# Four chained products with one matrix in three sweeps: a diagonal's second yield turned together with the next row's sums, weights loaded first, zero products on TensorE, ten load slots

### Which function is being tuned?

```python
def layer0(x, A, weights, bias):          # K = 3
    out = x @ weights[0]
    T_prev, T_curr = x, A @ x
    out = out + T_curr @ weights[1]
    for k in (2, 3):
        T_next = 2.0 * (A @ T_curr) - T_prev
        out = out + T_next @ weights[k]
        T_prev, T_curr = T_curr, T_next
    return out + bias

def layer1(x, A):
    Ax = A @ x
    return 1.0 - 0.1 * x - 0.01 * jnp.sum(x * Ax, axis=1, keepdims=True)

x = layernorm(x + layer0(x, adj, weights, bias))
x = layernorm(x + layer1(x, adj))
```

### Which lines change?

- The second yield of row r's diagonal is no longer turned by itself. It is put into the other half of the partitions of `turn_in`, and the transposes of row r+1's sums turn both. Only the last two rows of the first sweep (together) and the last row of the third keep transposes of their own for it.
- The two halves of a row's sums are added before the turn: ScalarE copies one half out of PSUM, and VectorE adds the other half to it. After the turn VectorE has one operation where it had two.
- In the first sweep the turn of a row's sums is placed at step 2 of the next row, where it was at step 1. GpSimd does the second yield's operand ahead of the next row's stage.
- The two loads of the weights are issued on the queue of the block loads, ahead of them; before, ScalarE issued them.
- TensorE multiplies zeros (bfloat16, 128 columns, into `spare`, with nothing read from them): 50 times at the start, and 10, 10 and 24 times between the first and the second sweep.
- The ring has ten slots. `again_in` goes, and the weights lie in the tile `sq`.

```diff
-SLOTS = 9
+SLOTS = 10
...
-        turn_at = min(1, needs)
+        turn_at = min(2, needs)
         row = Row(DOWN, r, items, rows[-1] if rows else None, turn_at=turn_at, post_at=turn_at, again_at=turn_at + 1)
         if 0 < r < nb - 1:
-            row.late_at(rows[-1], turn_at + 3, turn_at + 3, turn_at + 4)
+            row.carry_at = turn_at + 3
...
-        at = items.index(before[4]) + 1
-        row.late_at(rows[-1], at, at, min(at + 1, len(items)))
+        row.carry_at = items.index(before[4]) + 1
...
-        again_in = sb("again_in", [P, 2, wide])
...
-        w_all = sb("w_all", [P, 4, feat])
+        w_all = sq[:, 0]
...
         def _(sp):
+            for part in (low, high):
+                sp.dma_start(w_all[part], weights).then_inc(s_weights, 16)
             for b in p.loads:
...
-            for part in (low, high):
-                act.dma_start(w_all[part], weights).then_inc(s_weights, 16)
...
-                place = row.sums.gather % 2
                 act.wait_ge(*ended(row))
-                if place_free(row.sums):
-                    act.wait_ge(*place_free(row.sums))
-                if row.sweep == UP2:
-                    act.activation(turn_in[:, place, :], acc[:, row.place, :], ACT.Copy).then_inc(s_turn_a, 1)
-                else:
-                    act.activation(turn_in[low, place, :], acc[low, row.place, :], ACT.Copy).then_inc(s_turn_a, 1)
+                if place_free(row.sums.turn):
+                    act.wait_ge(*place_free(row.sums.turn))
+                part = slice(0, P) if row.sweep == UP2 else low
+                act.activation(turn_in[part, row.sums.place, :], acc[part, row.place, :], ACT.Copy).then_inc(s_turn_a, 1)
+
+            def gather_again(row, part=high):
+
+                act.wait_ge(s_again, row.agains)
+                if place_free(row.again_turn):
+                    act.wait_ge(*place_free(row.again_turn))
+                act.activation(turn_in[part, row.again_turn % 2, :], side[low, side_of(row), :], ACT.Copy
+                               ).then_inc(s_again_a, 1)
 
...
-            def late(row):
-                act.wait_ge(s_again, row.agains)
-                act.activation(again_in[low, row.place, :], side[low, side_of(row), :], ACT.Copy).then_inc(s_again_in, 1)
-                act.activation(again_in[high, row.place, :], acc[high, row.place, :], ACT.Copy).then_inc(s_again_in, 1)
...
             gather(p.down[-1])
+            gather_again(p.down[-2], low)
             for g in range(2):
                 round_half(p.up[0].items[0], g)
-            late(p.down[-2])
-            late(p.down[-1])
+            gather_again(p.down[-1])
             round_v1(nb - 1)
...
             for r in range(nb + 1):
+                if r >= 1:
+                    pool.wait_ge(s_taken, p.down[r - 1].yielded)
+                    nc.gpsimd.tensor_copy(operand[:, r - 1, :, 0, 1, :], h[:, (r - 1) % 2]).then_inc(s_v2_high, 1)
+                    pool.wait_ge(s_v2_high, r)
+                    nc.gpsimd.tensor_tensor(operand[:, r - 1, :, 1, 1, :], h[:, (r - 1) % 2], operand[:, r - 1, :, 0, 1, :],
+                                            ALU.subtract).then_inc(s_v2, 1)
                 if r < nb:
                     pool.wait_ge(s_x_act, nb + r + 1)
                     pool.wait_ge(s_x_dve, nb + r + 1)
                     if r >= 2:
-                        pool.wait_ge(s_taken, p.down[r - 2].again_turn + 1)
+                        pool.wait_ge(s_taken, p.down[r - 2].finished)
...
+            def idle(count):
+
+
+                for _ in range(count):
+                    nc.tensor.matmul(spare[:, 0, 0:P], zero[:], zero[:], start=True, stop=False,
+                                     skip_group_check=True)
...
+            def transpose(turn):
+                bank = free_bank(turn)
+                for t in range(tiles):
+                    last = nc.tensor.transpose(turned[:, bank, t, :], turn_in[:, turn % 2, t * P:(t + 1) * P], unit[:])
+                last.then_inc(s_turned, 1)
+
             def turn(row):
-                place, bank = row.sums.gather % 2, free_bank(row.sums.turn)
-                pe.wait_ge(s_turn_a, row.sums.gather + 1)
-                if row.items and row.sweep != UP2:
-                    pe.wait_ge(s_turn_d, row.sums.side + 1)
-                for t in range(tiles):
-                    last = nc.tensor.transpose(turned[:, bank, t, :], turn_in[:, place, t * P:(t + 1) * P], unit[:])
-                last.then_inc(s_turned, 1)
+
+                if row.sums.summed:
+                    pe.wait_ge(s_turn_d, row.sums.summed)
+                else:
+                    pe.wait_ge(s_turn_a, row.sums.gathered)
+                if row.carried:
+                    pe.wait_ge(s_again_in, row.carried.agains)
+                transpose(row.sums.turn)
 
             def turn_group(j):
-                sums = p.groups[j]
-                bank = free_bank(sums.turn)
-                pe.wait_ge(s_turn_a, sums.gather + 1)
-                for t in range(tiles):
-                    last = nc.tensor.transpose(turned[:, bank, t, :], turn_in[:, sums.gather % 2, t * P:(t + 1) * P],
-                                               unit[:])
-                last.then_inc(s_turned, 1)
+                pe.wait_ge(s_turn_a, p.groups[j].gathered)
+                transpose(p.groups[j].turn)
+
+            def turn_again(row):
+
+                pe.wait_ge(s_again_in, row.agains)
+                transpose(row.again_turn)
 
...
-            def turn_again(row):
-                bank = free_bank(row.again_turn)
-                pe.wait_ge(s_again_in, 2 * row.agains)
-                for t in range(tiles):
-                    last = nc.tensor.transpose(turned[:, bank, t, :], again_in[:, row.place, t * P:(t + 1) * P],
-                                               unit[:])
-                last.then_inc(s_turned, 1)
...
+            idle(50)
             for row in p.down:
                 row_steps(row, p.down[row.r - 2] if row.r >= 2 else None)
+            idle(10)
             turn(p.down[-1])
             for row in p.down[-2:]:
                 again(row)
-            for row in p.down[-2:]:
-                turn_again(row)
+            idle(10)
+            turn_again(p.down[-1])
+            idle(24)
             for row in p.up:
                 row_steps(row, None)
...
             def gather(row):
-                if row.sweep != UP2:
-                    dve.wait_ge(*ended(row))
-                    place = row.sums.gather % 2
-                    if place_free(row.sums):
-                        dve.wait_ge(*place_free(row.sums))
-                    nc.vector.tensor_copy(turn_in[high, place, :], side[high, side_of(row), :]).then_inc(s_turn_d, 1)
+
+                place = row.sums.place
+                dve.wait_ge(s_turn_a, row.sums.gathered)
+                nc.vector.tensor_tensor(turn_in[low, place, :], turn_in[low, place, :], side[high, side_of(row), :],
+                                        ALU.add).then_inc(s_turn_d, 1)
+
+            def gather_again(row, part=high):
+
+                place = row.again_turn % 2
+                dve.wait_ge(s_again_a, row.agains)
+                nc.vector.tensor_tensor(turn_in[part, place, :], turn_in[part, place, :], acc[high, row.place, :],
+                                        ALU.add).then_inc(s_again_in, 1)
 
...
                                         ).then_inc(s_var, 1)
+                if carried:
+                    finish(carried)
                 dve.wait_ge(s_std, n + 1)
...
-                    nc.vector.tensor_tensor(h[:, r % 2], stage[:, r % 2, :, 1], turned[:, bank, :, 0:feat], ALU.add)
-                    dve.drain()
-                    nc.vector.tensor_tensor(h[:, r % 2], h[:, r % 2], turned[:, bank, :, feat:P], ALU.add
+                    nc.vector.tensor_tensor(h[:, r % 2], stage[:, r % 2, :, 1], turned[:, bank, :, 0:feat], ALU.add
                                             ).then_inc(s_taken, 1)
+                    if row.carried:
+                        finish(row.carried)
...
-                r, bank = row.r, p.banks[row.again_turn][0]
+                    normalise(r, 1, raw[:, r:r + 1], open_count(r, r)).then_inc(s_y, 1)
+                else:
+                    nc.vector.tensor_tensor(h[:, 0], total[:, r], turned[:, bank, :, 0:feat], ALU.add
+                                            ).then_inc(s_taken, 1)
+                    dve.drain()
+                    normalise(r, 1, raw[:, r:r + 1], None, row.carried).then_inc(s_y, 1)
...
+            def finish(row, part=high):
+
+                r = row.r
+                gained = turned[:, p.banks[row.again_turn][0], :, part]
                 dve.wait_ge(s_turned, row.again_turn + 1)
                 if row.sweep == DOWN:
                     dve.wait_ge(s_x_operand, 2 * min(r + 1, nb - 1))
-                    nc.vector.tensor_tensor(raw[:, r], stage[:, r % 2, :, 0], turned[:, bank, :, 0:feat], ALU.add)
```

(116 more changed lines are left out.)

12 lines of the change are left out of this document (5 added, 7 removed).

### What did one profiled run look like?

One profiled execution on the slowest core, in us unless ns is written; L12 is line 12 of the kernel. 1 busy time (PEld: TensorE's weight loads), 2 busy tenths in 40 slices (PEclk: granted clock), 3 DMA queues, 4 the chain that ended last, 5 costly groups with the idle time before them and its releaser, 6 DMA issues.

```text
span 1694.0 us, 18657 instructions
## 1 busy us (share of the span) xinstructions
PE 1634.2 (96%) x7386; PEld 1040.8 (61%) x7386; DVE 1069.9 (63%) x1140; ACT 837.7 (49%) x907; POOL 112.6 (7%) x133
## 2 busy tenths in 40 slices
PE   7999999999999999899999999999999999999985
PEld 4444445556667777688888886556566665577332
DVE  1122334455677888788889887766666675667155
ACT  1112223344566677677777774544445554466010
POOL 0100000001111110000000000200100000000000
PEclk9999999999999999999999999999999999999999
DMA  9999999999999999799999996899999999999996
GB/s 383 387 422 421 421 422 421 422 421 421 421 421 418 407 358 374 308 352 375 373 379 373 373 386 281 362 390 409 404 421 421 421 422 422 420 422 421 421 422 265
DMA packets 93862, 668.28 MB, mean 394 GB/s; under 512 B 10448, under 2 KB 12624, under 8 KB 12624
## 3 DMA queue, kind: packets, MB, share of 16 engines
q1 hardware_dynamic: 91296, 664.84, 96.3%
q10 hardware_dynamic: 2480, 2.26, 0.4%
HBM read 664.96 MB, written 2.10 MB: 394 GB/s over the span
## 4 chain that ended last, share of the span: by engine, by line
PE 86%; DMA 9%; DVE 3%; ACT 1%; issue 1%; DVEq 0%; SPq 0%; ACTq 0%
PE acc L695 19%; PE acc L699 18%; PE acc L697 18%; PE acc L707 13%; DMA a_ring<-a_blocks 9%; PE spare L720 6%; PE side L707 3%; PE side L720 3%; PE spare L812 2%; DVE a_low L887 2%; PE turned L769 1%; PE turned L720 1%; ACT a_high L517 1%; PE turned L797 1%; DMA w_all<-weights 0%
## 5 line engine op out<-in xcount | busy, mean ns | idle before, releaser
L887 DVE TENSOR_TENSOR a_low<-a_ring,a_high 128x1024 fp32r<-128x1024 f32 x718 | 870.9, 1246 | 262.5 <-ACT a_high L517 246.9
L517 ACT ACTIVATE a_high<-a_ring 128x1024 fp32r<-128x1024 f32 x718 | 744.3, 1057 | 367.0 <-PE acc L699 196.5
L695 PE MATMUL acc<-a_high,operand 128*128 128x512 f32 x1436 | 573.1, 399 | 15.5 <-DVE a_low L887 13.3
L699 PE MATMUL acc<-a_high,operand 128*128 128x512 f32 x1436 | 560.9, 391 | 0.0
L697 PE MATMUL acc<-a_low,operand 128*128 128x512 f32 x1436 | 560.8, 391 | 0.0
L695 PEld LDWEIGHTS acc<-a_high,operand 128*128 128x128 f32 x1436 | 270.3, 188 | 108.8 <-DVE a_low L887 39.4
L707 PE MATMUL acc<-a_ring,raw 128*64 128x512 f32 x656 | 306.8, 601 | 0.6 <-DMA a_ring<-a_blocks 0.6
L707 PE MATMUL side<-a_ring,raw 128*64 128x512 f32 x656 | 306.8, 602 | 0.0
L699 PEld LDWEIGHTS acc<-a_high,operand 128*128 128x128 f32 x1436 | 270.1, 188 | 58.4
L697 PEld LDWEIGHTS acc<-a_low,operand 128*128 128x128 f32 x1436 | 270.6, 188 | 52.8
L707 PEld LDWEIGHTS acc<-a_ring,raw 128*64 128x64 f32 x656 | 83.1, 137 | 137.8 <-issue 130.9
(11 more groups left out here) (77 smaller groups left out, 642.2 us busy)
## 6 DMA issues: line engine op xcount, KB each, us to landing
a_ring<-a_blocks SPq DMA_DIRECT2D x632, 1024.0 KB, 11.5
a_ring<-x_halves SPq DMA_DIRECT2D x2, 1024.0 KB, 10.8
out<-total ACTq DMA_DIRECT2D x8, 256.0 KB, 9.5
w_all<-weights ACTq DMA_DIRECT2D x2, 64.0 KB, 6.6
bias_all<-bias ACTq DMA_DIRECT2D x1, 32.0 KB, 10.7
```

The source lines that it names most:

```text
L517: act.activation(a_high[:, n % HALVES, :], a_ring[:, b.slot, part], ACT.Copy).then_inc(s_high, 1)
L695: nc.tensor.matmul(acc[:, place, :], rounded, a_high[:, n % HALVES, part], start=first and t == 0, stop=False, skip_group_check=True)
L699: last = nc.tensor.matmul(acc[:, place, :], rest, a_high[:, n % HALVES, part], start=False, stop=False, skip_group_check=True)
L887: nc.vector.tensor_tensor(a_low[:, n % HALVES, :], a_ring[:, b.slot, part], a_high[:, n % HALVES, :], ALU.subtract).then_inc(s_low, 1)
```

### How fast was the old version?

| | |
|---|---|
| median of 3 runs | 1697.8 us (1694.49 to 1698.28) |
| the profiled execution | 1695.84 us, its span 1694.0 us, granted TensorE clock 0.996 |
| TensorE (PE) busy | 1634.2 us, 96% |
| VectorE (DVE) busy | 1069.9 us, 63% |
| ScalarE (ACT) busy | 837.7 us, 49% |
| GpSimd (POOL) busy | 112.6 us, 7% |
| DMA | 668.28 MB, mean 394 GB/s |

### What happened to the run time?

The kernel now needs 0.75% less time.

The changed kernel takes 1685.3 us (median of 4 runs, 1683.38 to 1685.94) against 1698.04 us for the kernel before in the same job: ratio 0.9925, 95% interval 0.991 to 0.994, so 10 to 15 us less. The profiled execution has a span of 1683.5 us.

A forecast was written before the change was run, and what follows sets the result against it. Bound by DMA from 100 to 500 us, by TensorE from 500 to 1150 us. Start 3.4, merged turns 4, slot 2.5 and crossing 1 sum to 10.9 us off 1697.8: 1687 us, between 1681 and 1694.

The forecast's parts named there:

- the merged turns: 28 groups of four transposes go, 0.60 us each at most; about ten lie where TensorE holds the kernel: 4 us off.
- the tenth slot: Loads run one block further ahead when the stretch held by TensorE ends: 1 MB at 421 GB/s, 2.5 us off.
- the early start: First 100 us: earlier weights and zero products let the loads regain what they lost there, 3.4 us off.
- Where work taken off TensorE pays: Only from 500 to 1150 us and in the first 100 us, where the DMA falls short of 421 GB/s.
- the crossing: Turn between the sweeps: fewer VectorE additions and one group of transposes less may give 1 us off.
- The first products: At the start: first small and block products begin about 4 us sooner and run about 3 us faster.
- The case against it: ScalarE copy then VectorE addition, about 1.3 us more, reaches TensorE in 15 or so rows: costs 20 us, 1707 us; slower 0.05.

### Why was the prediction right in its time, and which of its steps were not?

**The main cause.** The time fell by 12.7 us because the loads stand still for less time in the stretches where TensorE holds the kernel, and the merged turns, with the additions ahead of them, are the largest part that a run shows: alone they brought the kernel to 1692.8 us, 0.9960 of before (interval 0.9947 to 0.9972), 6.8 us. The rest, about 5.9 us, came with the tenth slot, the early start and the zero products together.

**Where work taken off TensorE pays: right, with a boundary set about 50 us too early.** The forecast was that it pays only where the loads fall short of 421 GB/s, and it named the stretch from 500 to 1150 us and the first 100 us. The load rates rose there (368 to 372, and 403 to 421 GB/s), and stayed at 421 from 100 to 500 us. But the stretch doesn't end at 1150 us: from 1150 to 1200 us the loads of the kernel before still moved only 396 GB/s, and 405 after. Behind 1200 us they run at 421 to 422 in both, and work taken off TensorE no longer pays, as forecast: the changed kernel's lead over the kernel before (how much earlier the same VectorE operation behind a turn stands in its trace) went on growing, by 0.46 us a row up to row 12 of the third sweep and to 12.2 us at row 14, but the loads took part of it back (10.4 us at the end).

**The merged turns: right in sign, probably too small, and the mechanism incomplete.** The forecast was 4 us for about ten groups of transposes, by TensorE's time alone, and 1 us for the crossing. With all other parts undone the merged turns, crossing included, brought 6.8 us (4.8 to 9.0), so the sum of 5 is just inside the interval. With 27 groups of transposes issued a second time, nothing else changed, the kernel took 1690.0 us, 0.9942 of before against 0.9925: only about 2.9 us came back. So taken as they stand the transposes account for no more than the forecast, and about 3.9 us is something that it left out. That difference has two weaknesses: its uncertainty by the intervals is about 4 us, and the 2.9 us was measured beside the tenth slot and the early start, where TensorE's time can be worth less than by itself. The traces show one thing that was left out. Before the change VectorE spent two operations of 0.69 us on the second yield just ahead of the next block's split, and at rows 5 and 6 of the third sweep TensorE's first product came 0.89 us after its opening product; now it comes 0.03 us after. In later rows it was never late. From row 3 to row 5 the lead grew by 3.0 us even in the kernel with the transposes issued twice, and one group of transposes accounts for only some 0.4 of that. VectorE's work was not put back by itself on the chip, so this share, about 2.6 us, is read from the traces and not from a run of its own.

**The start and the tenth slot: about right one at a time, wrong as a sum.** The forecast added 3.4 us for the start and 2.5 us for the slot as if they were separate. The weights moved first in the kernel before brought 3.6 us (0.9979, interval 0.997 to 0.9988). But with ten slots, the kernel with late weights and no zero products at the start took 0.9922 of before, no more than the changed kernel's 0.9925. The account that fits is that both fill the same hole: the loads stood still in the first 100 us because the ring was full while TensorE was late, and one more slot lets them go on just as an earlier TensorE does. The slot alone beside the merged turns lifted that stretch from 399 GB/s to 421 (414 in a second kernel with ten slots and a late start) and was worth 3.6 us; beside an early start, only 1.5 us. The intervals of both slot comparisons overlap, so the rates carry this account more than the times do. Together with the zero products the two are worth about 5.9 us, which is the forecast's 3.4 + 2.5, but that agreement is partly luck: the shares moved, and some of it belongs to the zero products at the crossing.

**The first products: half right.** The forecast was a start 4 us sooner and 3 us faster by the zero products. The first small products came 3.2 us sooner (7.17 us instead of 10.34) and their 16 took 2.02 us instead of 3.78. The first block products were not faster: 1.06 us each, as before, at a granted clock of 0.68 from 8 to 12 us, since the clock fell again after the zero products. No cost of it shows: the loads ran at 421 GB/s from 20 us on all the same.

**The crossing: wrong.** The forecast was 1 us less between the sweeps. From the last block product of the first sweep to the first product of the second it took 9.74 us before and 10.63 us after, 0.9 us more, and equally without the zero products: TensorE waited longer for the copy and the addition behind it (1.54 us even behind ten zero products, where the kernel before waited 0.81 us for its copies). What the 44 zero products do is keep the clock: without them TensorE entered the second sweep at a granted clock of 0.52, the 1.2 GHz level, with products 0.43 us apart, with them at 1.00 and 0.23 us apart. The other kernel with merged turns and no zero products fell there too (0.57 from 690 to 694 us), and the three others with them kept 1.00. The kernel before had none and kept 1.00 all the same, after waits of 0.81 and 2.01 us. The Trainium skill, "TensorE: Matmul & The Clock Gate", section "What's actually happening", says that "the default state is throttled, and activity releases the throttle"; the trace agrees at the crossing, with 1.00 behind products whose result nobody reads and 0.52 without them. The low clock took 2.7 us of TensorE's lead in the trace without them, of which 0.6 us was left at the end; in the measured times the difference was 2.9 us with overlapping intervals, so the price in time is not settled.

**The case against it: not seen.** The strongest way to a slower kernel was that the copy followed by the addition would reach TensorE in each row and cost 20 us. In the whole trace after, TensorE waited 1.0 us for those additions ahead of a row's turn, in 2 waits, one of them 0.8 us at the crossing. Between the row's end and its turn stands at least one block's multiplication, and the copy (0.59 us) and the addition (0.69 us) fit into it. The forecast also put the longer chain at 1.3 us more, which is its whole length: the kernel before already had two copies side by side, the longer one of 0.69 us, so the chain grew by only 0.6 us.

**What stays open.** The zero products of the start were not separated from the weights' order. And in the profiled execution of the changed kernel the clock fell to the lower level once more behind the second sweep (0.61 from 1036 to 1040 us, after a wait of 1.97 us), and the lead fell from 6.4 to 4.4 us there; the kernel with nine slots shows the same, and the kernels without the early start and with the transposes twice don't. The share of VectorE's work in the merged turns was not put back by itself. Whether the fall of the clock at 1036 us happens in most executions of the changed kernel, and hides part of the gain of its start, can't be told from one profile of each.

### What carries over to other kernels?

When a kernel is held by its loads in one stretch and by an engine in another, price a change by how much longer the loads then run at full rate, stretch by stretch, and don't add two changes that fill the same hole: the early start by itself, and the extra slot beside a late start, brought about 3.6 us each, and the start brought nothing that could be measured where the slot was there. And when work is merged off the busiest engine, look also at what the merge takes off the engine that feeds it: moving 1.4 us of VectorE work from ahead of a split removed a wait of 0.69 us at two rows, where the group of transposes that the merge was about was worth 0.4 us a row. And a lead that TensorE wins where the loads already run at full rate is not kept.

### What did the runs show of the hardware?

- The granted clock of TensorE fell after short waits in a span that was otherwise busy. Without zero products at the crossing, waits of 2.21 and 1.51 us, a turn between them, were followed by 0.52 from 684 to 690 us; in the changed kernel a wait of 1.97 us, which ended at 1036.30 us, was followed by 0.61 from 1036 to 1040 us. In the kernel with only the start undone the same wait of 1.97 us ended at 1039.65 us, and the clock stayed at 1.00. So the length of the wait alone didn't decide it. The changed kernel, then that one, each behind its wait:

```profile
1036.00:1040.00 4.00, 3.70 (x10) 1.33 (x12) 3.08 (x9) 0.30 (x1) 1.53 (x3) 0.61 0.00 0
```

```profile
1040.00:1044.00 4.00, 4.00 (x19) 1.71 (x16) 2.78 (x8) 0.30 (x1) 1.47 (x4) 1.00 0.00 0
```

- Fifty zero products ahead of the first real ones made the 16 small products that followed 1.8 us faster (2.02 us instead of 3.78), and yet the block products behind those ran at half speed (1.06 us against 0.59) until about 13 us, as they did at the start of the kernel before.
- A group of four transposes inside a stream of float32 products costs less than the 0.60 us that its record shows: the next product starts about 0.35 us behind it (1112.49 and 1112.85 us), and with one more group in each row the lead grew by 0.04 us a row from row 5 to row 12 of the third sweep instead of 0.46, so a group cost 0.42 us.
